# Attention and mixture-of-experts block: work on VectorE in turn with the row maxima, maxima split by another instruction, projections in the first half-steps, first normalisation a batch ahead

### What is the reference?

```python
# x: 8 batches x 512 tokens x 128 features, float32; c: 8 x 128
mod = (silu(c) @ wmod).reshape(8, 6, 1, 128)
sa, ca, ga, sb, cb, gb = ...            # six rows of 128 per batch
h = layernorm(x) * (1 + ca) + sa
# attention: 16 heads of 8, causal
q, k, v = h @ Wq.T + bq, h @ Wk.T + bk, h @ Wv.T + bv   # split into heads
q, k = rope(q), rope(k)                 # x * cos + (halves swapped, one negated) * sin
att = softmax(where(tril, q k^T / sqrt(8), -inf))
x = x + ga * ((att @ v) @ Wo.T + bo)
h = layernorm(x) * (1 + cb) + sb
# mixture of experts: 8 experts, top 2 of softmax(h @ router), capacity 768,
# gelu(h @ w1 + b1) @ w2 + b2, weighted and added to its tokens, layernorm
x = x + gb * moe(h)
```

### What does the change do?

The order of jobs in the ring now alternates across half-steps where both kinds are equal in number. On VectorE a half-step is other work, first search, other work, second search; the two products of a rotation, the two halves of the V copy and the statistics are cut up for it. The maxima lie in memory in the order of their parts, and are split into two bfloat16 parts by two scalar_tensor_tensor instructions in place of a copy and a subtraction. The projections are made in half-steps 0 and 1 (before 2 and 3). The first normalisation and its transposition are made in half-steps 14 and 15 of the body before, for batch i + 3, and those of batch 2 ahead of the loop. Body 5 so works on a ninth, cleared slot of X. On GpSimd both rotation sums come in half-step 6, after the mask; on ScalarE the other copies are put ahead of the exponentials of their half-step, most of them one half-step later than before. The turned maxima and the turned output move one half-step earlier on TensorE.

```diff
...
-PROJ_STEPS = (2, 3)
-ROPE_STEPS = (3, 4)
+PROJ_STEPS = (0, 1)
+ROPE_STEPS = (1, 2)
...
-    halves = []
+    halves, last = [], "m"
     for t in range(H):
         step, e = t // 2, 5 * (t // 4) + (0, 1, 2, 4)[t % 4]
         ex = [("e", e + n, step, t % 2 if step % 2 == 0 else (t % 2) * 2 + n) for n in range((1, 1, 2, 1)[t % 4])]
         mx = [("m", n, *maxima[n]) for n in range(taken[(t - 2) % H], taken[(t - 2) % H + 1])]
-        halves.append([job for two in zip_longest(*((ex, mx) if len(ex) > len(mx) else (mx, ex))) for job in two if job])
+        first_e = len(ex) > len(mx) or (len(ex) == len(mx) and last == "m")
+        halves.append([job for two in zip_longest(*((ex, mx) if first_e else (mx, ex))) for job in two if job])
+        last = halves[-1][-1][0]
...
             def body(i, par, a=True, m=True):
 
-                held[WORK_BANK], held[PV_BANK] = (s["x2_sb"], i + 1), (s["Y_sb"], STACKS * i + 2)
+                held[WORK_BANK] = (s["hT_sb"], i + 3) if a or m else (s["x2_sb"], i + 1)
+                held[PV_BANK] = (s["Y_sb"], STACKS * i + 2)
                 for t in range(H):
                     ring(i, par, t, m)
-                    if a and t == 1:
-                        turn_x(i + 2)
+                    if a and t in PROJ_STEPS:
+                        project(i + 2, par, PROJ_STEPS.index(t))
+                    if t == 3:
+                        turn_max(i, 1)
                     if t in (2, 3):
                         values(i - 1, 1 - par, 3, t == 2)
-                    if a and t in PROJ_STEPS:
-                        project(i + 2, par, PROJ_STEPS.index(t))
-                    if t == 4:
-                        turn_max(i, 1)
                     if t == 5:
                         turn_h2(i)
-                    for g, step in enumerate(VALUE_STEPS):
-                        if t in (step, step + 1):
-                            values(i, par, g, t == step)
                     if m and t == 8:
                         project_v(i + 1, 1 - par)
                     if t == 9:
@@ -699,8 +698,13 @@
                         turn_max(i + 1, 0)
                     if t == 12:
                         project_out(i, 1 - par)
-                    if t == 14:
+                    if t == 13:
                         turn_att(i)
+                    if a and t == 15:
+                        turn_x(i + 3)
+                    for g, step in enumerate(VALUE_STEPS):
+                        if t in (step, step + 1):
+                            values(i, par, g, t == step)
...
-            def norm_first(b, after):
-                act.wait_ge(s["rstdA"], after)
-                if not isinstance(b, int) or b > 0:
-                    act.wait_ge(s["hT_ps"], b)
-                for a in range(QT):
+            def norm_first(b, after, blocks):
+                if 0 in blocks:
+                    act.wait_ge(s["rstdA"], after)
+                    if not isinstance(b, int) or b > 0:
+                        act.wait_ge(s["hT_ps"], b)
+                for a in blocks:
                     ins = act.activation(xn[:, P * a:P * a + P], X[:, bass.ds(b + 1, 1), P * a:P * a + P].rearrange("p o f -> p (o f)"),
                                          ACT.Identity, bias=nmA[:, bass.ds(QT * b + a, 1)], scale=rsA[:, bass.ds(QT * b + a, 1)])
-                ins.then_inc(s["xnA"], 1)
+                if QT - 1 in blocks:
+                    ins.then_inc(s["xnA"], 1)
...
+            norm_first(2, 3, range(QT))
+            turn_x(2, 0)
...
                 for t in range(H):
-                    exps(i, t)
-                    if a and t == 0:
-                        norm_first(i + 2, 3)
-                    if a and t == 1:
-                        turn_x(i + 2, par)
-                    if t == 3:
-                        values(i - 1, 1 - par, 3)
                     if t == 4:
                         max_rows(i, 1)
-                    if t == 5:
+                        values(i - 1, 1 - par, 3)
+                    if t == 6:
                         turn_h2(i)
+                    if m and t == 12:
+                        max_rows(i + 1, 0)
+                    if t == VALUE_STEPS[1] + 2:
+                        values(i, par, 1)
+                    if t == 13:
+                        project_out(i)
+                    if a and t in (14, 15):
+                        norm_first(i + 3, 3, (0, 1) if t == 14 else (2, 3))
+                    exps(i, t)
                     if a and t in (6, 7):
                         part1(i + 2, t - 6)
                     if a and t in (8, 9):
                         part2(i + 2, t - 8)
-                    if t == VALUE_STEPS[1] + 1:
-                        values(i, par, 1)
-                    if m and t == 11:
-                        max_rows(i + 1, 0)
-                    if t == 12:
-                        project_out(i)
+                if a:
+                    turn_x(i + 3, 1 - par)
...
-                    if a and t in (5, 6):
-                        rope_sum(i + 2, t - 5)
-                    if a and t in (9, 10):
-                        part3(i + 2, t - 9)
                     if t % 4 == 2:
                         mask(i, t // 2 - 1, 1)
                     if t % 4 == 3:
@@ -1089,8 +1096,13 @@
                     if t % 4 == 0:
                         mask(i, t // 2 - 2, 23)
                         mask(i, t // 2 - 1, 23)
+                    if a and t == 6:
+                        rope_sum(i + 2, 0)
+                        rope_sum(i + 2, 1)
                     if a and t in (7, 8):
                         rest1(i + 2, t - 7)
+                    if a and t in (9, 10):
+                        part3(i + 2, t - 9)
...
+            def rope_table(b, t, k):
+                if k == 0:
+                    dve.wait_ge(s["proj_ps"], 2 * b + t + 1)
+                    if t == 0 and (not isinstance(b, int) or b > 0):
+                        dve.wait_ge(s["parts_sb"], 2 * b)
+                table = cf[("cos", "sin")[k]]
+                dve.scalar_tensor_tensor(rope[:, 2 * t + k, :], MISC[WORK_BANK], bq4[:, 2 * t:2 * t + 1], table, ALU.add, ALU.mult)\
+                   .then_inc(s["rope_sb"], 1)
+
...
-                o = nmx[:, hf, qt, :].rearrange("p (j h) -> p h j", h=2)[:, :, j:j + heads]
+                o = nmx[:, hf, qt, :].rearrange("p (h j) -> p h j", h=2)[:, :, j:j + heads]
                 dve.tensor_reduce(o, S[:, 2 * slot:2 * slot + 2, 0:heads * w].rearrange("p h (e n) -> p h e n", e=heads), axis=AX_X,
                                   op=ALU.max, negate=True).then_inc(s["job_free"], 1)
 
-            def ring(i, half, m):
-
-                for n, (kind, index, pair, qt) in enumerate(HALVES[half]):
-                    place = FIRST_OF_HALF[half] + n
-                    if kind == "m" and half < 2:
-                        maxima(i, index, pair, qt, place)
-                    elif kind == "m" and m:
-                        maxima(i + 1, index, pair, qt, place)
+            def ring(i, half, m, number):
+
+
+                jobs = [(n, job) for n, job in enumerate(HALVES[half]) if job[0] == "m"]
+                if number < len(jobs) and (m or half < 2):
+                    n, (_, index, pair, qt) = jobs[number]
+                    maxima(i if half < 2 else i + 1, index, pair, qt, FIRST_OF_HALF[half] + n)
 
             def split_max(b, hf):
 
                 dve.wait_ge(s["job_free"], NJ * b + NJ // 2 * (hf + 1))
-                m = nmx[:, hf].rearrange("p q (j h) -> p q h j", h=2)
-                hi = mpart[:, hf, :, 0, :].rearrange("p q (h j) -> p q h j", h=2)
-                lo = mpart[:, hf, :, 1, :].rearrange("p q (h j) -> p q h j", h=2)
+                m = nmx[:, hf]
+                hi, lo = [mpart[:, hf, :, n, :] for n in range(MROWS)]
                 c = Chain("msplit", 4 * b + 2 * hf)
-                c.link(dve.tensor_copy(hi, m))
-                c.step(dve.tensor_tensor(lo, m, hi, ALU.subtract))
+                c.link(dve.scalar_tensor_tensor(hi, m, 1.0, m, ALU.mult, ALU.max))
+                c.step(dve.scalar_tensor_tensor(lo, m, 1.0, hi, ALU.mult, ALU.subtract))
...
                 for t in range(H):
+                    if a and t in ROPE_STEPS:
+                        rope_table(i + 2, ROPE_STEPS.index(t), 0)
+                    if m and t == 9:
+                        values_half(i + 1, 1 - par, 0)
+                    if t == 10:
+                        logits_in(i)
+                    if t == 14:
+                        residual(i)
+                    if t == 15:
+                        stats_rows(i, i, "statO", bstO, (2, 3))
+                    ring(i, t, m, 0)
+                    if a and t in ROPE_STEPS:
+                        rope_table(i + 2, ROPE_STEPS.index(t), 1)
                     if t == 2:
                         split_max(i, 1)
-                    if a and t in ROPE_STEPS:
-                        rope_part(i + 2, ROPE_STEPS.index(t))
```

(76 more changed lines are left out.)

### What did one profiled run look like?

One profiled execution on the slowest core, in us unless ns is written; L12 is line 12 of the kernel. 1 busy time (PEld: TensorE's weight loads), 2 busy tenths in 40 slices (PEclk: granted clock), 3 DMA queues, 4 the chain that ended last, 5 costly groups with the idle time before them and its releaser, 6 DMA issues.

```text
span 718.5 us, 12502 instructions
## 1 busy us (share of the span) xinstructions
PE 448.9 (62%) x3877; PEld 243.4 (34%) x3877; DVE 416.4 (58%) x992; ACT 276.5 (38%) x364; POOL 378.0 (53%) x517
## 2 busy tenths in 40 slices
PE   1541776988688877887789875320025999888300
PEld 1220333434334343443334332110012677566300
DVE  1432875585577876778778501467774655531177
ACT  2402045565566565766557563010000332223022
POOL 3225114457637566465854645078007577777444
PEclk9955578797989899999989889555555999999755
DMA  7472774633344435445342000401002222321273
GB/s 138 108 154 52 209 202 96 135 83 83 84 97 105 105 71 116 102 102 132 86 102 50 18 23 17 137 15 8 0 1 47 65 81 81 105 83 50 70 193 117
DMA packets 72372, 63.24 MB, mean 88 GB/s; under 512 B 14776, under 2 KB 63416, under 8 KB 72320
## 3 DMA queue, kind: packets, MB, share of 16 engines
q1 hardware_dynamic: 69248, 56.04, 33.0%
q0 software_dynamic: 3072, 6.49, 3.4%
HBM read 32.25 MB, written 26.06 MB: 81 GB/s over the span
## 4 chain that ended last, share of the span: by engine, by line
PE 29%; DVE 21%; DMA 13%; SPq 12%; issue 12%; POOL 7%; ACT 4%; DVEq 1%; ACTq 0%; POOLq 0%
DVE nmx L1274 5%; PE S L774 5%; PE S L596 5%; DMA turned<-rope 4%; PE S L765 4%; SPq L314 4%; PE S L552 3%; DVE rope L1452 2%; SPq L304 2%; PE S L525 2%; PE S L606 2%; ACT PT L844 2%; DMA brb<-in_br 2%; POOL rope L998 1%; SPq L417 1%
## 5 line engine op out<-in xcount | busy, mean ns | idle before, releaser
L1274 DVE TENSOR_REDUCE nmx<-S 128x2 f32<-128x768 f32 (+3 forms) x176 | 190.9, 1118 | 50.7 <-PE S L532 49.4
L844 ACT ACTIVATE PT<-S 128x1024 f32<-128x1024 f32 x160 | 159.0, 1021 | 92.5 <-PE S L552 92.5
L1016 POOL TENSOR_SCALAR_AFFINE_SELECT PT<-PT 128x256 f32<-128x256 f32 x256 | 95.8, 407 | 115.1 <-ACT PT L844 115.0
L525 PE MATMUL S<-Kt,Qt 48*128 48x128 bf16 (+3 forms) x512 | 74.0, 343 | 36.3 <-DVE nmx L1274 26.2
L596 PE MATMUL S<-PT,V 128*32 128x512 f32 (+3 forms) x1056 | 92.4, 471 | 1.5 <-POOL PT L1016 1.5
L1147 POOL DMA_INDIRECT PT<-h_scr,Qt x48 | 50.4, 1050 | 57.4 <-issue 50.2
L552 PE MATMUL S<-Qt,Kt 50*128 50x384 bf16 (+3 forms) x512 | 66.9, 329 | 20.2 <-DVE nmx L1274 9.7
L1157 POOL DMA_INDIRECT acc_scr<-PT,Qt x48 | 49.2, 1026 | 19.2 <-issue 13.1
L532 PE MATMUL S<-masks 64*128 64x128 bf16 (+2 forms) x704 | 58.2, 247 | 0.2 <-issue 0.2
L998 POOL TENSOR_TENSOR rope<-rope,turned 128x512 f32<-128x512 f32 x14 | 17.5, 1265 | 74.0 <-DMA turned<-rope 74.0
L946 ACT ACTIVATE PT<-S,Qt 128x768 f32<-128x768 f32 x32 | 28.8, 901 | 69.7 <-PE S L765 69.7
(11 more groups left out here) (183 smaller groups left out, 697.0 us busy)
## 6 DMA issues: line engine op xcount, KB each, us to landing
qk_scr<-parts SPq DMA_DIRECT2D x32, 192.0 KB, 2.8
Qt<-qk_scr SPq DMA_DIRECT2D x32, 192.0 KB, 4.3
Kt<-qk_scr SPq DMA_DIRECT2D x32, 192.0 KB, 4.5
turned<-rope SPq DMA_DIRECT2D x32, 128.0 KB, 2.4
qk_scr<-parts SPq DMA_DIRECT2D x32, 128.0 KB, 2.8
acc_scr<-RB SPq DMA_DIRECT2D x8, 512.0 KB, 6.1
V<-in_w SPq DMA_DIRECT2D x16, 256.0 KB, 3.3
RB<-rden_scr SPq DMA_DIRECT2D x72, 32.0 KB
```

The lines of the kernel that those rows point to most:

```text
L525: pe.matmul(bank[:, e * w:e * w + w], Qt[rows, par, j, P * qt:P * qt + P], Kt[rows, par, j, 0:w], start=(e == 0), stop=False, skip_group_c ...
L844: act.activation(o, banks, ACT.Exp, scale=SCALE).then_inc(s["score_free"], 1)
L1016: pool.affine_select(out=blocks, in_=blocks, compare_op=ALU.is_ge, fill=0.0, base=0, pattern=[[0, 2], [1, P]], channel_multiplier=-1).then ...
L1274: dve.tensor_reduce(o, S[:, 2 * slot:2 * slot + 2, 0:heads * w].rearrange("p h (e n) -> p h e n", e=heads), axis=AX_X, op=ALU.max, negate= ...
```

### How long did it take before?

| what | before |
|---|---|
| time, median of 3 (lowest to highest) | 715.64 us (715.11 to 719.51) |
| the profiled execution | 720.24 us |
| its span | 718.5 us |
| TensorE matmul (PE) busy | 448.9 us, 62% |
| VectorE (DVE) busy | 416.4 us, 58% |
| GpSimd (POOL) busy | 378.0 us, 53% |
| ScalarE (ACT) busy | 276.5 us, 38% |
| row maxima on VectorE (L1274), 176 of them | 190.9 us busy |

### What did the forecast say?

The prediction took TensorE and VectorE, neither full, as pacing each other, so gains come from TensorE's waits: 8 to 15 us, less 1 to 3 us before the loop and two half-operations, net 6 to 13; 706 us, range 696 to 716.

### What happened to the run time?

The edit cost 1.3% of the run time.

| | before | after |
|---|---|---|
| median | 717.41 us (4 runs, 715.11 to 719.51) | 725.96 us (4 runs, 725.27 to 730.47) |
| profiled span | 718.5 us | 724.8 us |

The ratio of after to before is 1.0133, with a 95% interval of 1.0076 to 1.0191: the change made the kernel 1.3% slower.

What follows compares the result with a forecast made beforehand.

Steps and rivals of the forecast that it cites:

- The bound: In the attention loop's eight batches no engine is full; TensorE and VectorE pace each other through three PSUM slots, period about 44 us.
- the sum: Attention loop: 1.5 to 3 us a batch in some five of six batches with projections, 8 to 15 us in all.
- 32 us of waits for maxima: Whole attention loop: TensorE waits 32 us for row maxima; alternating searches gives slots back up to one 0.7 us product earlier.
- other three kinds of wait: TensorE in the whole loop: 6.5 us for the rotation's bank, 6 us for exponentials, 1.7 us for normalised rows.
- The early projections: Projecting two half-steps earlier lands swapped halves before GpSimd needs them; GpSimd idled 7.89 us there, ScalarE and scores 1 us.
- Normalising a batch ahead: Takes about 1 us of ScalarE and transposition off each batch's head; costs 1 to 3 us before the loop.
- The other form of the split: Split of the maxima: one of two instructions took 1.17 us, 0.2 undisturbed; saves about 1 us, half the time.
- The way to the other side: ScalarE's copies ahead of exponentials delay scores and masks 1 us in eight batches, no gain: 724 us; slower by over 1%: 0.09.

### Why was the prediction wrong?

**The main cause.** The change took 30 us of short waits for row maxima away from TensorE and gave back 23 us in longer ones, and behind seven of the eight longer ones TensorE ran at about half its clock for a while. The new wait is that of the second half's scores for their maxima rows: 3.0 us before, 25.8 us after, about 3.2 us in every batch. The rows come late because SyncE sends them behind the denominators and the swapped halves, and the denominators depend on a product with V that now comes behind the projections and the turned maxima. With SyncE sending the rows first the kernel took 713.7 us instead of 726.0, with a wait of 6.5 us. With the late rows left as they were but TensorE kept at work in the wait by products that nobody reads, it took 710.7 us: the clock granted from 96 to 430 us rose from 0.85 to 0.94. The price of the wait was thus mostly the half clock behind it.

**The sum of the loss.** The attention loop went from 357.5 to 366.6 us. TensorE does the same 3002 matmuls in it; they took 284.7 us before and 297.3 after, 12.6 us more, and the time in which none ran fell from 72.7 to 69.3 us. So slower matmuls are more than the whole loss. The two runs bear this out. With the rows sent first the matmuls took 283.7 us, and none ran for the same 69.3 us: other waits had taken the place of the one that went. With the wait filled, the matmuls without the filler took 267.4 us.

**The bound was read rightly, the sum was not.** The prediction said that no engine was full, that VectorE and TensorE paced each other through the ring, and that the gain had to come from TensorE's waits. It found 32 us of waits for maxima, and 30 us of them did go. Of the other three kinds of wait that it meant to shorten none fell: 6.5 us for the bank that the rotation holds both times, 7.4 and 7.7 us for exponentials up to 440 us, 1.7 us for normalised rows both times. The step that failed is the next one: it took 1.5 to 3 us a batch off the waits, 8 to 15 us in all, and let the period shrink by that. TensorE's idle time in the loop fell by 3.5 us, since it met the maxima rows at its next joint, and the matmuls, whose time the sum took as given, grew by 12.6 us. In the trace before, the rows were already tight: TensorE waited 0.28 and 2.73 us for them in the last two batches. With VectorE's turns alone put on the kernel before, with the projections where they had been, the waits for maxima fell by 22 us and the time rose by 2%, to 728.9 us.

**The early projections.** The prediction expected the swapped halves to land before GpSimd needed them. GpSimd's wait for them did fall, from 46.9 to 25.2 us between 96 and 440 us, but part of that is the sum's own move to half-step 6. The transfer itself still left late: the rotation's products were done at 295.44 us and it went at 299.91, since SyncE was waiting for the denominators. When the swap was sent ahead of the rows and the denominators, it left 0.2 us after the products and the kernel took 708.9 us. With the projections put back, and the turned maxima and a copy on ScalarE with them, the kernel took 721.4 us, so these moves together carry part of the loss under SyncE's old order, about 1%. The prediction also read ScalarE's idle time there as 1 us. The 1.01 us in its row is the length of an exponential; ScalarE had stood idle for 3.06 us, and the scores behind it for 1.07.

**Normalising a batch ahead.** It was to take about 1 us off the head of each batch and to cost 1 to 3 us ahead of the loop. The products ahead of the loop started 1.5 us earlier, so no such price shows. The wait for normalised rows stayed at 1.7 us, and no run took this part alone, so its own worth is open.

**The other form of the split.** It was to save about 1 us, half of the time. That came true: from 96 us on the two instructions of the fifteen splits took 16.5 us before and 8.6 us after, about 1 us a batch less, though the loop was no shorter for it. (The trace before has its 1.17 us three times on the chain and not in two batches.) But the form is no way out of GpSimd's shadow: with VectorE's turns alone put on the kernel before, its first instruction took 5.66 us once and 5.64 us once, while GpSimd worked without a break. The Trainium skill, page "SBUF — State Buffer", section "SBUF: two separate sides", says that VectorE's instructions with two inputs in SBUF and GpSimd's that read SBUF exclude one another. The new split reads the maxima twice. The trace of that run agrees as far as 5.66 us against 0.18 shows it.

**The way to the other side.** The prediction also named a way to a slower kernel, 724 us, by ScalarE's copies coming ahead of its exponentials. The size was near the measured 726 by chance, for the way was another: TensorE waited 7.7 us for exponentials after and 7.4 us before, up to 440 us. The wait that grew was for a DMA.

**The clock** was in no term of the sum, though the trace before showed 0.84 in one stretch of 55 us and 0.97 in another. The profile behind one stall of the kernel after has 0.53 for 3.57 us in which TensorE never paused; behind the same point, with the wait filled by work, it has 1.00. The Trainium skill, page "TensorE: Matmul & The Clock Gate", section "Loop structure matters more than you think", calls a loop bad that has a long wait for a DMA between its matmuls, since the TensorE clock then goes cold. The trace after agrees for waits of 2.4 to 4.3 us, once a batch: the product with the V weights behind the wait took 2.07 us in six of seven batches, and 1.16 us in all seven with the filler.

**What stays open.** With the rows sent first, the V product was still at half clock in five of seven batches, and 19.0 us of waits for exponentials had appeared. Which of the two kept that kernel from being faster wasn't tried apart. How the loss divides between late denominators and the turned maxima coming earlier isn't settled either, as the run with the projections put back moved both. Nor is the loss with VectorE's turns alone, 2% without late denominators, explained in full: 10.6 us of waits for the rows and 7.2 us behind the two long instructions are part of it.

### What carries over to other kernels?

When a change takes many short waits from an engine, look up what it will meet at its next joint, above all a transfer on a queue that sends in a fixed order: that order has to follow the order in which its sources get ready, and moving work on one engine can turn this round. A wait is not worth its length alone. Read the granted clock in the stretch behind it, since one long stall in place of many short ones can cost twice, and if the stall can't be removed, work in it may pay. To tell the two costs apart, compare TensorE's busy time for the same matmuls in both kernels.

### What did the runs show of the hardware that had not been expected?

- Useless matmuls made the kernel faster. Twenty of them (2.33 us) in each batch's wait took the median from 726.0 to 710.7 us, and the granted clock from 0.85 to 0.94 over 334 us.
- A VectorE instruction of 0.18 us took 5.66 us while GpSimd worked without a break, and ended within 0.1 us of GpSimd's break. It outlasted not one of GpSimd's instructions but a run of them.
- The order of SyncE's transfers that made the kernel after 12 us faster (713.7 us) made the kernel before 3.3% slower (741.4 us).
- A transfer that made TensorE wait 19 us less left its idle time in the loop as it was, 69.3 us, and the gain came from its matmuls, 283.7 us in place of 297.3.
